# A recommender head on one core: w_top in the one-hot matrices' place, the pair in four pieces, wide near products, key base made on the chip

## The edit

- w_top's blocks land in `hot` and no longer in `rows[1]`; the pair's rows follow in four pieces, all on SyncE's queue and with a semaphore each. The small inputs stand between the pieces.
- The near products take the features' transpose, rearranged by four DMAs into three partitions, as the moving side: one matmul of 512 columns in place of four of 128. The near constants shrink from 16x128 columns to 128; the far constants are loaded later.
- The keys' base is made on the chip from iotas in place of a loaded constant, and the keys are made ahead of the features. The bf16 identity is a copy of `ident`. The features are turned early.
- The choosing goes through the tables in the order 3, 0, 2, 18, so the first is one of VectorE's; the lines' product stands later, as does VectorE's last scoring pass.
- The extra rounds are one loop with a condition in place of six loops of 32, 16, ... 1 rounds.

```diff
-        wt_sb = rows[1][...][:, 0:TP * NTOP]...
+        wt_sb = hot[...][:, 0:TP * NTOP]...
 def extra_rounds(eng, extra, one_round):
             with eng.If(extra > 0):
-                for span in SPANS:
-                    made = eng.snap(extra // (2 * span) * (2 * span), ...)
-                    with eng.If(made + span <= extra):
-                        with eng.Fori(0, span) as one:
-                            one_round(eng.snap(made + one + 1, ...))
+                with eng.Fori(0, MAX_ROUNDS - 1 - STATIC) as one:
+                    with eng.If(one < extra):
+                        one_round(eng.snap(one + 1, ...))
 # sync
-            sp.dma_start(wd_sb[:, :], ...); sp.dma_start(dense_sb[:, :, :], ...); sp.dma_start(last_rows[:, :], ...)
             sp.wait_ge(w_rest_in, 16)
-            pair_half(0)
-            sp.wait_ge(wsum_ready, 1 + TP - W_VEC)
-            pair_half(1)
-            sp.dma_start(half_sb[:, :].bitcast(U16), half_dram[:, :]).then_inc(half_in, 16)
+            pair_rows(0, 0)
+            sp.dma_start(wd_sb[:, :], ...).then_inc(small_in, 16)
+            sp.dma_start(last_rows[:, :], ...).then_inc(small_in, 16)
+            pair_rows(0, 1)
+            sp.dma_start(dense_sb[:, :, :], ...).then_inc(small_in, 16)
+            pair_rows(1, 0)
+            sp.dma_start(near.bitcast(U16), half_dram[:, 0:P]).then_inc(near_in, 16)
+            pair_rows(1, 1)
+            sp.wait_ge(features_t_ready, 1)
+            for n in range(4):
+                sp.dma_start(blocks_of[32 * n:32 * n + 3, :, :], features_t[0:3 * J, n, :]).then_inc(blocks_in, 16)
+            sp.dma_start(half_sb[:, P:].bitcast(U16), half_dram[:, P:]).then_inc(half_in, 16)
             sp.wait_ge(packed_ready, PIECES)
             whole(0, BY_VEC[0])
 # scalar: the features' copy goes ahead of the first pack; six diagonals stand ahead of keep_weights(2)
+            act.wait_ge(features_turned, 1)
+            act.activation(features_t[:, :, :], ps_feat, ACT.Copy).then_inc(features_t_ready, 1)
             act.wait_ge(w_moved, 1)
 # tensor
 def nearness(n, k):
-                for j in range(4 * k, 4 * k + 4):
-                    mm = pe.matmul(ps_near[k % 2][:, j - 4 * k, :], near[:, j, :], features_t[:, n, :], ...)
-                mm.then_inc(near_ready, 1)
+                pe.matmul(ps_near[k % 2][:, :, :], near[32 * n:32 * n + 3, :],
+                          blocks_of[32 * n:32 * n + 3, 4 * k:4 * k + 4, :], ...).then_inc(near_ready, 1)
             dots_of_pair(0, 8)
-            pe.wait_ge(half_in, 16); pe.wait_ge(features_ready, 1); <four transposes of features>
-            dots_of_pair(8, 16)
-            pe.wait_ge(features_t_ready, 1)
+            pe.wait_ge(near_in, 16)
+            pe.wait_ge(blocks_in, 16 * 4)
             nearness(0, 0)
             nearness(0, 1)
-            dots_of_pair(16, 20)
+            dots_of_pair(8, 12)
...
+            pe.wait_ge(half_in, 16)
+            choose(0)
             pe.wait_ge(halves_ready, 2)
             <four products into ps_moved>
-            choose(0)
             for k in range(4):
                 nearness(2, k)
+            choose(1)
+            for k in range(4):
+                nearness(3, k)
             <lines: 16 products of rows[1] into ps_lines>
-            choose(1)
-            for k in range(4):
-                nearness(3, k)
             choose(2)
 # vector
-            score(1, 0)
-            read_chosen(0)
             add_up(0)
             add_up(1)
+            read_chosen(0)
+            score(1, 0)
+            read_chosen(1)
             add_up(2)
```

More of the change, by code:

```diff
@@ L22 @@
 EXTRA = 0
-SPANS = (32, 16, 8, 4, 2, 1)
 J_SHIFT = 19
@@ L34 @@
 RUNS = ((1, 2), (4, 18), (19, 24), (25, 26))
-SCORED = PAIR + BY_VEC
+SCORED = (BY_VEC[0],) + PAIR + (BY_VEC[1],)
 class Steps:
@@ L53, in bf16_bits, with constants @@
     return (bits >> 16).astype(np.uint16)
-def constants(J, C, VOCAB):
+def constants(J, C):
     q = np.arange(P)
-    near = np.zeros((P, J, P), np.float64)
+    near = np.zeros((P, P), np.float64)
     far = np.zeros((P, J, C), np.float64)
     c = np.arange(C)
+    for n in range(4):
+        near[32 * n], near[32 * n + 1], near[32 * n + 2] = 2 * q, -256, -1
     for j in range(J):
-        near[j, j] = 2 * q
-        near[J + j, j] = -256
-        near[2 * J + j, j] = -1
         far[64 + j, j] = 2 * c * BIG
@@ L70, in constants @@
     far[64 + 3 * J + 1, :] = -BIG * (c * c % 256)
-    half = np.concatenate([near.reshape(P, -1), far.reshape(P, -1), np.eye(P)], 1)
+    half = np.concatenate([near, far.reshape(P, -1)], 1)
     shifted = np.zeros((P, P + 2))
@@ L74, in constants @@
     rest = np.stack([1 - q * q, q % 2 == 0, q % 2 == 1, 0 * q], 1)
-    tabs = np.concatenate([np.arange(a, b) for a, b in RUNS])
-    base = ((np.arange(J) + 1 << J_SHIFT)[:, None] + tabs * VOCAB).reshape(1, -1).repeat(P, 0)
-    return bf16_bits(half), np.concatenate([shifted, rest, base], 1).astype(np.float32)
+    return bf16_bits(half), np.concatenate([shifted, rest], 1).astype(np.float32)
 def recommender_head(nc, dense, sparse, tables, w_bot_t, b_bot, w_top, b_top, out):
@@ L106, in recommender_head @@
     assert C % PIECES == 0 and 4 * J <= 64 and C * P < 1 << 14 and max(SCORED) < T - 1
-    assert sum(SPANS) >= MAX_ROUNDS - 1 - STATIC
     table_rows = tables.rearrange("t v d -> (t v) d")
-    half_const, full_const = constants(J, C, VOCAB)
+    half_const, full_const = constants(J, C)
     half_dram = nc.inline_tensor(half_const, "half_const")
@@ L128, in recommender_head @@
         packed = sb("packed", [P, D // 2, C2, 2])
-        wt_sb = rows[1][:, :, :].rearrange("p c d -> p (c d)")[:, 0:TP * NTOP].rearrange("p (c n) -> p c n", c=TP)
         diags = sb("diags", [P, DIAGS, P])
         hot = sb("hot", [P, 2, J, P])
+        wt_sb = hot[:, :, :, :].rearrange("p n j q -> p (n j q)")[:, 0:TP * NTOP].rearrange("p (c n) -> p c n", c=TP)
         idx = sb("idx", [P, J, T], I32)
@@ L139, in recommender_head @@
         btop_sb = sb("btop_sb", [D, NTOP // D])
[L140 to L144, removed]
+        half_sb = sb("half_sb", [P, P + J * C], BF16)
+        full_sb = sb("full_sb", [P, P + 2 + 4])
+        near = half_sb[:, 0:P]
+        far = half_sb[:, P:P + J * C].rearrange("p (j c) -> p j c", j=J)
+        ident_h = sb("ident_h", [P, P], BF16)
         lower, same, upper = (full_sb[:, k:k + P] for k in (0, 1, 2))
@@ L153, in recommender_head @@
         iota_left = sb("iota_left", [P, (STATIC + 1) * SLOTS])
-        key_base = full_sb[:, P + 6:P + 6 + L].rearrange("p (j t) -> p j t", j=J)
+        first_of = sb("first_of", [P, NC])
+        key_base = sb("key_base", [P, J, NC])
         ident = sb("ident", [P, P])
@@ L252, in recommender_head @@
         features_t = sb("features_t", [P, 4, P], BF16)
+        blocks_of = sb("blocks_of", [P, J, P], BF16)
         scores = sb("scores", [P, 4, C])
@@ L292, in recommender_head @@
         small_in = sem("small_in")
+        near_in = sem("near_in")
         half_in = sem("half_in")
         full_in = sem("full_in")
-        pair_in = [sem(f"pair_in{k}") for k in range(2)]
+        pair_in = [sem(f"pair_in{k}") for k in range(4)]
         vec_in = [sem(f"vec_in{k}") for k in range(2)]
@@ L314, in recommender_head @@
         features_t_ready = sem("features_t_ready")
+        blocks_in = sem("blocks_in")
         near_ready = sem("near_ready")
@@ L357, in recommender_head @@
         block = ctx.enter_context(nc.Block())
-        N_X = 16
+        N_X = 17
         def load_slots(eng):
@@ L372, in extra_rounds @@
             with eng.If(extra > 0):
-                for span in SPANS:
-                    made = eng.snap(extra // (2 * span) * (2 * span), min_val=0, max_val=MAX_ROUNDS)
-                    with eng.If(made + span <= extra):
-                        with eng.Fori(0, span) as one:
-                            one_round(eng.snap(made + one + 1, min_val=1, max_val=MAX_ROUNDS))
+                with eng.Fori(0, MAX_ROUNDS - 1 - STATIC) as one:
+                    with eng.If(one < extra):
+                        one_round(eng.snap(one + 1, min_val=1, max_val=MAX_ROUNDS))
         def if_more(eng, n, one_slot, s=1):
@@ L390, in _, with pair_rows @@
             sp.dma_start(wt_sb[:, 0:W_FIRST, :], blocks[:, 0:W_FIRST, :]).then_inc(w_first_in, 16)
[L391 to L395, removed]
+            def pair_rows(k, piece):
                 beside = (PAIR[1] - PAIR[0]) * VOCAB * D
-                sp.dma_start(rows[k][:, :, :].rearrange("p c d -> p (c d)"),
-                             bass.AP(tables.tensor, PAIR[0] * VOCAB * D + k * C * D,
-                                     [[C2 * D, P // 2], [beside, 2], [1, C * D]])).then_inc(pair_in[k], 16)
+                of = slice(piece * CP, (piece + 1) * CP)
+                sp.dma_start(rows[k][:, of, :].rearrange("p c d -> p (c d)"),
+                             bass.AP(tables.tensor, PAIR[0] * VOCAB * D + (k * C + piece * CP) * D,
```

(107 more changed lines are left out.)

## The program it belongs to

```python
emb = jax.vmap(lambda tab, idx: tab[idx], in_axes=(0, 1))(tables, sparse_features)  # tables [26, 12500, 64], idx [2048, 26]
sparse_vec = jnp.transpose(emb, (1, 0, 2)).reshape(B, NUM_TABLES * EMBED_DIM)       # [2048, 1664]
dense_vec = dense_features @ W_bot + b_bot                                          # [2048, 13] @ [13, 64]
z = jnp.concatenate([sparse_vec, dense_vec], axis=1)
top = z @ W_top + b_top                                                             # W_top [1728, 256]
out = jax.nn.sigmoid(jnp.mean(top, axis=1))                                         # [2048]
```

## The kernel as it stood

| what | before |
|---|---|
| time, median of 3 runs | 105.48 us |
| time of the profiled execution; its span | 105.97 us; 103.8 us |
| busy: TensorE, VectorE, ScalarE, GpSimd | 70%, 76%, 52%, 56% |
| chain that ended last: TensorE, ScalarE, DMA, issue, VectorE | 48%, 18%, 17%, 8%, 5% |
| pair products (L660), 128 matmuls of 196 columns | 26.3 us busy |
| diagonals (L484), 64 of 405 ns | 19.9 us busy |
| gathers in rounds (L439) | 43: 40 in the five fixed rounds, 3 in the last |
| mean granted TensorE clock | 0.943 |

### Its profile

How to read it: one execution, slowest core, us unless ns; L and a number is a source line. 1 busy time by engine, 2 the same in 40 slices (tenths; PEclk the granted TensorE clock), 3 DMA queues, 4 the chain that set the end, 5 groups by cost and what they waited for, 6 DMA issues and landing times.

```text
span 103.8 us, 1401 instructions
## 1 busy us (share of the span) xinstructions
PE 72.4 (70%) x455; PEld 65.2 (63%) x455; DVE 79.0 (76%) x184; ACT 53.8 (52%) x130; POOL 58.3 (56%) x69
## 2 busy tenths in 40 slices
PE   0000697031883299999999999789799988996342
PEld 0000492020652299999799999679599987995331
DVE  3699999999999969999999991005899469594490
ACT  0563510699789994999999986210630017000000
POOL 3377777877777877777777777777874000000000
PEclk9999999999999556999999999999999999999955
DMA  2999999999999999961111111111111000000000
GB/s 62 340 328 409 379 439 372 443 395 388 359 442 429 399 347 388 456 257 33 25 25 28 32 28 33 25 25 25 25 25 25 6 0 0 0 0 9 3 3 3
DMA packets 5249, 18.21 MB, mean 175 GB/s; under 512 B 1543, under 2 KB 3655, under 8 KB 4727
## 3 DMA queue, kind: packets, MB, share of 16 engines
q1 hardware_dynamic: 2183, 15.12, 37.2%
q0 software_dynamic: 1888, 1.94, 8.1%
q10 hardware_dynamic: 1168, 1.03, 3.0%
HBM read 18.08 MB, written 0.01 MB: 174 GB/s over the span
## 4 chain that ended last, share of the span: by engine, by line
PE 48%; ACT 18%; DMA 17%; issue 8%; DVE 5%; DVEq 1%; ACTq 0%
PE ps_s L660 20%; DMA rows<-in_tables 12%; ACT packed L491 7%; ACT hot L478 6%; PE ps_sel L634 5%; DMA rows<-in_w_top 5%; PE ps_s L725 5%; PE ps_sel L708 5%; PE ps_a L708 3%; PE ps_turn L708 3%; ACT diags L484 2%; PE ps_near L654 2%; DVE picked L1068 1%; PE ps_turn L625 1%; PE ps_sel L706 1%
## 5 line engine op out<-in xcount | busy, mean ns | idle before, releaser
L439 POOL DMA_INDIRECT got<-in_tables,flat x43 | 41.6, 967 | 13.1 <-issue 13.1
L660 PE MATMUL ps_s<-packed,diags 128*128 128x196 f32 x128 | 26.3, 358 | 1.8 <-issue 1.8
L660 PEld LDWEIGHTS ps_s<-packed,diags 128*128 128x128 f32 x128 | 23.9, 204 | 2.0 <-issue 1.9
L484 ACT ACTIVATE diags<-ident,w_scale 128x128 f32<-128x128 f32 x64 | 19.9, 405 | 0.0
L434 POOL DMA_INDIRECT got_e<-in_tables,flat_e x16 | 15.8, 987 | 7.3 <-issue 4.6
L478 ACT ACTIVATE hot<-ps_near,full_sb 128x512 f32<-128x512 f32 x16 | 9.9, 684 | 13.7 <-PE ps_near L654 13.7
L491 ACT ACTIVATE packed<-rows 128x3136 f32<-128x3136 f32 x4 | 12.2, 3054 | 5.6 <-DMA rows<-in_tables 5.5
L1036 DVE TENSOR_TENSOR rows<-rows,ps_w 128x3136 f32<-128x3136 f32 x4 | 13.6, 3414 | 0.9 <-DMA rows<-in_tables 0.9
L596 PE MATMUL ps_a<-spread_in,ones 128*128 128x128 f32 x6 | 2.4, 497 | 14.2 <-DVE spread_in L848 11.1
L1068 DVE TENSOR_REDUCE picked<-ps_sel 128x4 f32<-128x392 f32 x8 | 4.4, 564 | 9.8 <-PE ps_sel L708 9.8
L596 PEld LDWEIGHTS ps_a<-spread_in,ones 128*128 128x128 f32 x6 | 1.5, 312 | 15.3 <-issue 11.1
(11 more groups left out here) (187 smaller groups left out, 122.0 us busy)
## 6 DMA issues: line engine op xcount, KB each, us to landing
rows<-in_tables SPq DMA_DIRECT2D x4, 3136.0 KB, 12.5
half_sb<-half_const SPq DMA_DIRECT2D x1, 936.0 KB, 17.4
rows<-in_w_top SPq DMA_DIRECT2D x1, 896.0 KB, 9.1
rows<-in_w_top ACTq DMA_DIRECT2D x1, 768.0 KB, 5.4
got<-in_tables,flat POOLq DMA_INDIRECT x43, 2.4
got_e<-in_tables,flat_e POOLq DMA_INDIRECT x16, 9.0
full_sb<-full_const ACTq DMA_DIRECT2D x1, 235.0 KB, 6.9
idx<-in_sparse SPq DMA_DIRECT2D x1, 208.0 KB, 2.6
```

What stands on the lines that cost most here:

```text
L439: pool.indirect_dma_start(got[:, b, s, :], None, table_rows, bass.IndirectOffsetOnAxis(ap=flat[:, b, s:s + 1], axis=0)).then_inc(landed, 16)
L484: act.activation(diags[:, d % DIAGS, :], ident[:, :], ACT.Copy, scale=w_scale[:, d:d + 1]).then_inc(diag_made, 1)
L660: pe.matmul(ps_pair, diags[:, d % DIAGS, :], packed[:, d // 2, :, d % 2], start=d == 0, stop=d == D - 1).then_inc(diag_used, 1)
```

## A guess before measuring

The prediction took TensorE's pair products to bound the middle, starting once ScalarE has packed the last pair piece. Its terms summed as 105.5 - 3.4 - 1.1 - 1.7 = 99.3 us, range 96.8 to 102.2.

## Measured

The kernel now needs 4.9% less time.

The kernel takes 100.41 us (median of 4 executions, 100.21 to 102.37) against 105.5 us before: a ratio of 0.951, 95% interval 0.947 to 0.956. A few executions, here the one of 102.37 us, run disturbed at a longer time, and the ratios leave them out.

A forecast was written before the change was run, and what follows sets the result against it.

The forecast's parts named there:

- The start: Up to the first pair product: first pack 5.5 us earlier, near 13.5 us; last pack ends near 32.8 us, saving 3.4 us.
- The slower kernel that the forecast warned of: Small inputs land at 24 us, weights' scale 2 us later, products start near 38.5 us: 106.7 us; slower by over 1% 0.06.
- The forecast's transfer rate: Pair's rows move at 340 to 456 GB/s; at 400 GB/s a piece of 1.6 MB takes an estimated 4 us.
- The products: TensorE's interleaved pair products keep about 30.6 us, since wide near products do not shorten ScalarE's one-hot copies.
- The jump: VectorE's jump over six unentered copies of the extra rounds, 2.79 us of issue: one copy saves 1.7 us.
- the choosing behind the products: Behind the pair products, the first table's choosing covers the waits for halves and copied scores, saving 1.1 us.
- The forecast's two waits: Behind the pair products: 0.75 us for the two halves and 0.26 us for the copied scores, both covered by choosing.

## Looking back

### Why the prediction was right, but for one term

The change was forecast at 99.3 us in a range of 96.8 to 102.2; it measured 100.41 us, 5.1 us less than before. The gain comes from two of its parts: the pair's rows waited for in pieces, and the extra rounds written as one loop. With either of them undone the kernel took about 103 us. One more part, the wide near products, gives 1.6 to 1.75 us back.

- **The start, forecast at -3.4 us, measured -3.10 us.** The forecast said that the first pack would move by 5.5 us, to 13.5 us, and that VectorE's third spread and TensorE's mask turns would take part of it back. The pack moved to 13.65 us. With the packs waiting for whole halves again, the first pack began at 18.17 us, the products 2.3 us later, and the kernel took 102.6 to 103.1 us. The forecast took the spread to stay at 20.59 us; it came at 21.55 us, since the dense input, now behind two pieces on the queue, held up TensorE until 18.48 us. That input was not moved by itself, so the price of its place is read from the trace alone. The slower kernel that the forecast warned of, with the small inputs landing behind all four pieces at 24 us and the weights' scale 2 us later than before, did not come: the scale was made at 18.77 us, against 21.90 us before. The forecast's transfer rate, 340 to 456 GB/s, has 328 as its lowest full slice on the profile's page; no term hangs on that.
- **w_top's new place brings nothing.** The forecast didn't price it apart from the pieces. With w_top back in the second row buffer, and the pair's last two pieces waiting for its sums, the kernel took 100.1 us; the DMA engines moved 404 GB/s from 6 to 24 us, against 402 with the new place.
- **The products, forecast to keep their length, measured -0.55 us** (30.62 to 30.07 us). All of it lies in the first 16 of them: 4.52 us at a granted clock of 0.64, against 5.12 us at 0.56. In the traces of the six variants of this kernel those 16 took from 4.32 to 5.42 us, so this gain cannot be put down to the change and counts as luck. The other 25.6 us kept their length, but not for the forecast's reason, that ScalarE's one-hot copies set it: they stand in the chain before, and in the chain after TensorE alone does.
- **The jump, forecast at -1.7 us, measured -2.28 us** (2.89 to 0.61 us). With the six loops back, the gap was 2.86 us again; there a second gap of 1.03 us opened further on, and the kernel took 103.3 us. That the jump is paid by the code that it skips was as forecast, and the size was set too small. A packet of instructions lies inside the long gap, but that the wait is for it was not shown.
- **The step that failed is the choosing behind the products, forecast at -1.1 us and measured +0.62 us.** The forecast's two waits, 0.75 and 0.26 us in the chain (1.01 us, not quite its 1.1), did go: the first table's choosing covers the pair's halves, and the scores' copy lies among near products. But the choosing of table 0 took 5.87 us instead of the 4.1 us that the same group takes elsewhere. The granted clock was 0.54 from 70.2 to 73.9 us, most of it at the lower of its two levels, 1.2 of 2.4 GHz. In the 2.0 us before the fall TensorE's products were busy 1.24 us and its weight loads 0.23 us; before the change the same stretch had 1.26 and 0.92 us, and no fall followed. The forecast had held the wide near products to be neutral. With the near products narrow again, on loaded constants and without the rearranging DMAs, the clock stayed up, the choosing took 4.1 us and the kernel 98.66 us; the stretch from the products' end to VectorE's last sum was then 1.4 us shorter than before, so without the fall the forecast's 1.1 us was there. With the wide form kept and eight products added in TensorE's waits, the kernel took 98.83 us. So the wide form, with its idle stretches, costs 1.6 to 1.75 us, and TensorE's clock is how.

The Trainium skill's page TensorE: Matmul & The Clock Gate, section Part 1: The HAM clock gate, says that "the default state is throttled, and activity releases the throttle". These runs agree: added work without any use made the kernel faster (100.41 to 98.83 us).

Which stretch the clock falls behind is open. In the kernel after, the wide near products of table 2 leave the same waits, 0.56 and 0.20 us, and no fall follows them; with the waits of table 0 alone filled, the profiled execution showed the fall behind table 2 instead (0.61 from 77.2 to 81.0 us). What of the wide form counts, its 3 partitions in place of 128 or its quarter of the weight loads, was not separated.

The terms as measured (-3.10, -0.55, +0.62, -2.28) make -5.3 us of the span, where the forecast had -6.2. The choosing missed by 1.7 us and the start by 0.3; the jump gave 0.6 and the first products' clock 0.55 more than forecast. So the total is nearer than its largest term. The last 0.2 us of the 1.1 us lie between the spans of the two profiled executions and the medians of the times.

### What to carry to other kernels

Where a long load feeds a chain, look for the wait's size before its buffer: signalling by piece gained 2.3 us here, and freeing the buffer for an earlier issue nothing, since the DMA engines were full anyway. Code that isn't entered can still cost at the jump over it: look for issue gaps at branches, and keep the body short. And a replacement that gives TensorE the same columns in fewer instructions isn't neutral where it stands between waits: look at the granted clock of the stretch behind it.

### What the runs showed of the hardware that was not expected

The clock fell behind a stretch whose waits are short: the longest in the near products was 0.56 us, and products were busy 1.24 of 2.0 us. With four products of 392 columns added in each of the two late near stretches it stayed up. A jump's price depends on the code between: 2.9 us over six copies of a loop's body on VectorE, 0.6 us over one.
